# Down products of 19 routed chunks of a mixture-of-experts layer summed with the model dimension on the partitions

## The chip, the cores and the metric

One Trainium2 chip, 8 cores. Each core runs the same program on one sequence of the batch (512 tokens, 256 features); the cores exchange nothing. The metric is the device time in microseconds of the slowest core.

## What is computed

One layer: a state-space (Mamba-2 style) block, then a mixture-of-experts block, each between layer norms with a residual. The change touches only the second block:

```python
probs = softmax(h @ router_w.T); top_vals, top_idx = top_k(probs, 4)
comb = zeros(N, 16) with the 4 normalised top_vals          # N = 512 tokens, 16 experts
g = einsum('nh,ehi->eni', h, w_gate); u = einsum('nh,ehi->eni', h, w_up)      # i = 176
y = einsum('eni,eih->enh', silu(g) * u, w_down)
routed = einsum('enh,ne->nh', y, comb)
shared = silu(h @ sh_gate) * (h @ sh_up) @ sh_down                            # 704 wide
out = x + layernorm(routed + sigmoid(h @ sh_gate_w) * shared)
```

Every expert is computed for every token, and the weights `comb` (12 of 16 of them zero for a token) scale the hidden values before the down product. So `routed` is one matrix product over all 16 x 176 = 2816 hidden rows.

## The kernel before

All matrix products of this block keep fp32 accuracy by splitting each operand into a high part in the reduced fp32r format and the low rest, and summing three products (high by high, high by low, low by high). TensorE is given `lhsT` (the stationary operand, loaded into the array) and a moving operand whose columns stream past it.

The hidden rows are cut into chunks of 128: 6 shared ones and 22 routed ones. A step `s` of the list `STEPS` (L45) handles one chunk: shared chunks twice, once for each half of the tokens (steps 0 to 11), then the routed chunks on all 512 tokens (steps 12 to 33, `FIRST_ROUTED` is 12). A routed step goes like this:

- **SyncE** loads the raw weights (`load_raw`, L295) and, from a scratch tensor in DRAM, the expert weight of each token spread over the rows of the chunk (`load_spread`, L312). Its queue is in order; the spread loads begin only when the router's result `comb_t` has been turned by TensorE (`turn_comb`, L1318) and stored.
- **ScalarE** makes the high part of the weights (`high_weights`, L523), **GpSimd** the low part (`low_weights`, L373).
- **TensorE**, `up(s)` (L1252): 6 matmuls of 512 columns for the gate (weights stationary, the 512 tokens moving), then 6 for the up projection, through the helper `three` (L1036 to L1040).
- **ScalarE** `silu_gate` (L571), **VectorE** `hidden` (L943: times the spread, times the up projection), **ScalarE** `hidden_high` (L583), **VectorE** `hidden_low` (L961). The result is the hidden tile `h` with hidden rows on the partitions and 512 tokens in the free dimension; it carries the names `seg_hi` and `seg_lo` in the profile, since it reuses their memory.
- **TensorE**, `down(s, qs)` (L1285): for each of 4 token tiles `q`, three matmuls with the 128 tokens of `h` stationary and the 256 columns of the down weights moving (L1297 to L1299). The 4 results, tokens on the partitions, stay in 4 PSUM banks (`out_cols(q)`, banks 6, 0, 5 and 2) and accumulate over all steps.

TensorE's order is written out by hand (L1349 on): `up(s)` and then `down(s - 2)`. The last three steps are different: `up(33)` has no down behind it; then, for token tiles 0 to 2, the downs of steps 31 and 32 run, then `down(33)` of tiles 0 to 2 (each counts up `out_filled`), and then all three steps for tile 3.

The shared sum is gated per token: `gate_shared(i)` (L933) on VectorE multiplies two tiles of it (`shared_cols`, banks 6 and 5) by `sg` and writes them to `out_cols`, after step 11 for tiles 0 and 1 and after step 12 for tiles 2 and 3. Tiles 1 and 3 land in banks 0 and 2, which the router used before, so TensorE first runs one dummy product over each (`mark`, L1325, behind `up(8)` and `up(12)`) so that later matmuls add to what VectorE wrote. The downs of step 12 wait for the gating.

At the end VectorE takes the statistics of each tile as it is filled (`final_stats`, L1008, `final_norm`, L1012), GpSimd the power, ScalarE subtracts the mean, VectorE adds the residual, and SyncE stores.

## Time and profile before

| | |
|---|---|
| device time, median of 3 runs | 185.47 us (185.44 to 186.03) |
| device time of the profiled execution | 185.21 us |
| its span, slowest core (core 4) | 183.4 us |
| spans of the 8 cores | 180.6 to 183.4 us |
| PE (TensorE matmul) busy | 171.9 us, 94% |
| DVE (VectorE) busy | 109.1 us, 59% |
| ACT (ScalarE) busy | 89.5 us, 49% |
| POOL (GpSimd) busy | 83.3 us, 45% |

The device time of a run is about 1.8 us longer than the span of its slowest core. A matmul is pipelined, so its recorded duration (395 ns for 512 columns) is longer than its share of the engine; what a matmul costs in a full stream is the distance from its start to the start of the next. A plain fp32 matmul leaves two matmul records for a call (L1163: 16 calls, 32 records), an fp32r matmul and a transpose leave one. Stages of core 4 in the span: state-space block to about 56 us, shared steps from there to about 80 us, routed steps to 178 us, and the last norm and stores.

### The profile page before, as it was taken

The page shows a single profiled execution, that of the slowest core. Times are in us where ns is not written, and L with a number is a line of the kernel's source. Part 1 is how long each engine was busy: PE and PEld are TensorE (multiplying, and loading weights), DVE is VectorE, ACT ScalarE, POOL GpSimd, SP SyncE. Part 2 cuts the span into 40 slices and gives each one's busy share as a digit, 9 for nine tenths or more (in the row PEclk, how much of TensorE's full clock was granted, in tenths as well). Part 3 has the DMA queues.
Part 4 walks back from the last instruction along what each step waited for, and adds up shares of the span by engine and source line. Part 5 has one row for each costly group of instructions (what it writes and reads, how often), then busy time and mean ns, then how long its engine had stood idle before and what let it go on. Part 6 is the DMA issues. An engine that isn't in the chain of part 4 may idle for free.

```text
span 183.4 us, 2896 instructions; the slowest of 8 cores (180.6 to 183.4 us)
## 1 busy us (share of the span) xinstructions
PE 171.9 (94%) x1032; PEld 146.8 (80%) x1032; DVE 109.1 (59%) x245; ACT 89.5 (49%) x158; POOL 83.3 (45%) x73
## 2 busy tenths in 40 slices
PE   5989998998999999999979999999999999999980
PEld 4667766886779999998768888888888888888870
DVE  0569886778776657832647675554454444555564
ACT  3364979961753364372163654444444444442231
POOL 2248399756839600074056465444444444440012
PEclk9999999999999999999999999999999999999998
DMA  4870700000431420009937789865545665120003
GB/s 121 201 218 0 255 6 0 2 0 15 119 99 54 120 89 0 5 7 71 306 128 229 185 194 220 148 162 158 165 153 167 175 171 148 65 61 2 0 0 114
DMA packets 11199, 19.87 MB, mean 108 GB/s; under 512 B 1824, under 2 KB 4512, under 8 KB 11184
## 3 DMA queue, kind: packets, MB, share of 16 engines
q1 hardware_dynamic: 10752, 19.53, 39.6%
q10 hardware_dynamic: 432, 0.15, 0.4%
q8 instruction: 8, 0.13, 0.3%
q14 instruction: 7, 0.06, 0.1%
HBM read 19.12 MB, written 0.56 MB: 107 GB/s over the span
## 4 chain that ended last, share of the span: by engine, by line
PE 69%; DVE 10%; DMA 8%; ACT 5%; issue 3%; POOL 1%; SPq 1%; POOLq 1%; DVEq 0%
PE bank L1038 13%; PE bank L1039 13%; PE bank L1040 13%; PE bank L1297 6%; PE bank L1298 6%; PE bank L1299 6%; DMA win_raw<-in_moe 5%; PE bank L1208 4%; DVE conv L693 3%; DMA x_in<-in_x 2%; PE bank L1148 2%; ACT conv L464 1%; SPq L317 1%; PE bank L1163 1%; PE bank L1191 1%
## 5 line engine op out<-in xcount | busy, mean ns | idle before, releaser
L375 POOL TENSOR_TENSOR w_lo<-win_raw,w_hi 128x768 fp32r<-128x768 f32 x15 | 28.0, 1868 | 34.7 <-ACT w_hi L530 34.1
L591 ACT ACTIVATE seg_hi<-bank 128x512 fp32r<-128x512 f32 (+2 forms) x34 | 17.8, 522 | 47.5 <-DVE bank L953 46.5
L375 POOL TENSOR_TENSOR win_lo<-win_raw,win_hi 128x768 fp32r<-128x768 f32 (+1 forms) x13 | 23.5, 1805 | 26.7 <-ACT win_hi L530 26.1
L1038 PE MATMUL bank<-xt_hi,win_hi 128*128 128x512 f32 (+2 forms) x84 | 30.6, 364 | 1.4 <-DVE bank L953 1.1
L950 DVE TENSOR_TENSOR weighted<-bank,spread 128x512 f32<-128x512 f32 x22 | 15.2, 692 | 26.7 <-ACT bank L581 23.0
L965 DVE TENSOR_TENSOR seg_lo<-bank,seg_hi 128x512 fp32r<-128x512 f32 (+2 forms) x34 | 20.3, 597 | 18.1 <-ACT seg_hi L591 17.9
L1039 PE MATMUL bank<-xt_lo,win_hi 128*128 128x512 f32 (+2 forms) x84 | 29.9, 356 | 0.0
L1040 PE MATMUL bank<-xt_hi,win_lo 128*128 128x512 f32 (+2 forms) x84 | 29.9, 356 | 0.0
L1038 PE MATMUL bank<-xt_hi,w_hi 128*128 128x512 f32 (+1 forms) x72 | 26.1, 363 | 0.7 <-DVE xt_lo L846 0.4
L1039 PE MATMUL bank<-xt_lo,w_hi 128*128 128x512 f32 (+1 forms) x72 | 25.7, 357 | 0.0
L1040 PE MATMUL bank<-xt_hi,w_lo 128*128 128x512 f32 (+1 forms) x72 | 25.7, 357 | 0.0
L953 DVE TENSOR_TENSOR bank<-weighted,bank 128x512 f32<-128x512 f32 (+2 forms) x34 | 20.4, 601 | 6.2 <-PE bank L1040 3.3
L1038 PEld LDWEIGHTS bank<-xt_hi,win_hi 128*128 128x128 f32 (+1 forms) x84 | 15.4, 183 | 4.4 <-POOL win_lo L375 1.3
L581 ACT ACTIVATE bank<-bank 128x512 f32<-128x512 f32 x22 | 12.9, 584 | 11.5 <-PE bank L1040 11.5
L1040 PEld LDWEIGHTS bank<-xt_hi,win_lo 128*128 128x128 f32 (+1 forms) x84 | 15.4, 183 | 2.6
L1039 PEld LDWEIGHTS bank<-xt_lo,win_hi 128*128 128x128 f32 (+1 forms) x84 | 15.4, 183 | 1.9
L1298 PE MATMUL bank<-w_lo,seg_hi 128*128 128x256 f32 x60 | 17.0, 283 | 0.0
L1297 PE MATMUL bank<-w_hi,seg_hi 128*128 128x256 f32 x60 | 16.9, 282 | 0.0
L1299 PE MATMUL bank<-w_hi,seg_lo 128*128 128x256 f32 x60 | 16.9, 281 | 0.0
L1038 PEld LDWEIGHTS bank<-xt_hi,w_hi 128*128 128x128 f32 x72 | 13.5, 188 | 2.8 <-issue 1.0
L1040 PEld LDWEIGHTS bank<-xt_hi,w_lo 128*128 128x128 f32 x72 | 13.5, 188 | 2.1
L1297 PE MATMUL bank<-win_hi,seg_hi 128*128 128x256 f32 (+1 forms) x52 | 15.0, 289 | 0.1
(172 smaller groups left out, 338.8 us busy)
## 6 DMA issues: line engine op xcount, KB each, us to landing
win_raw<-in_moe SPq DMA_DIRECT2D x27, 384.0 KB, 4.2
spread<-comb_scratch SPq DMA_DIRECT2D x8, 256.0 KB, 4.5
spread<-comb_scratch SPq DMA_DIRECT2D x4, 224.0 KB, 3.8
spread<-comb_scratch SPq DMA_DIRECT2D x4, 192.0 KB, 4.5
spread<-comb_scratch SPq DMA_DIRECT2D x4, 160.0 KB, 3.8
x_in<-in_x SPq DMA_DIRECT2D x2, 256.0 KB, 4.8
win_raw<-in_W_in SPq DMA_DIRECT2D x2, 256.0 KB, 7.1
win_raw<-in_W_in SPq DMA_DIRECT2D x1, 512.0 KB, 8.6
```

Of the source, the lines that this page charges most:

```text
L375: nc.gpsimd.tensor_tensor(w_lo[slot_of(c)][:, w_cols(c)], raw[c % RAW_SLOTS][:, w_cols(c)], f32(w_hi[slot_of(c)][:, w_cols(c)]), ALU.subtr ...
L581: nc.scalar.activation(p_g[b][:], p_g[b][:], ACT.Silu).then_inc(sem("silu_g_done"), 1)
L591: nc.scalar.activation(h_hi[s % H_SLOTS][rows, cols], hidden_bank(s)[rows, cols], ACT.Copy).then_inc(sem("h_hi_done"), 1)
L950: nc.vector.tensor_tensor(weighted[b][:], p_g[b][:], spread[r % SPREAD_SLOTS][:], ALU.mult).then_inc(sem("weighted_done"), 1)
L953: nc.vector.tensor_tensor(hidden_bank(s)[rows, cols], weighted[b][rows, cols], hidden_bank(s)[rows, cols], ALU.mult).then_inc(sem("hidden_ ...
L965: nc.vector.tensor_tensor(h_lo[s % H_SLOTS][rows, cols], hidden_bank(s)[rows, cols], f32(h_hi[s % H_SLOTS][rows, cols]), ALU.subtract).the ...
L1038: nc.tensor.matmul(dst, lh, rh, start=start, stop=False)
L1039: nc.tensor.matmul(dst, lh, rl, start=False, stop=False)
L1040: return nc.tensor.matmul(dst, ll, rh, start=False, stop=stop)
L1297: nc.tensor.matmul(dst, hh[:, tokens(q)], hi, start=(s == (0, EARLY)[q // PAIR] and q % PAIR == 0), stop=False, skip_group_check=True)
L1298: nc.tensor.matmul(dst, hh[:, tokens(q)], lo, start=False, stop=False, skip_group_check=True)
L1299: last = nc.tensor.matmul(dst, hl[:, tokens(q)], hi, start=False, stop=(s in (EARLY - 1, FIRST_ROUTED - 1, len(STEPS) - 1)), skip_group_ch ...
```

## The change

Steps 12 to 30, the first 19 routed ones, get another down product, `down_wide`: the 128 x 128 blocks of the down weights are stationary (two of them, `k` = 0 and 1, for the 256 features) and the 512 tokens of `h` move. Each such step is 6 matmuls of 512 columns in place of 12 of 256 columns, and the sum lies features on the partitions in two PSUM banks (`p_wide`, banks 0 and 2). When `down(30)` is done, ScalarE copies both banks to SBUF (`keep_wide`, just before its part of step 33; the tile `wide_sum` reuses `conv`, fp32). TensorE turns them back per token tile with plain fp32 matmuls against the identity, adding to `out_cols(q)` (`turn_wide`: 2 calls of 128 columns for each of 4 tiles), just before the downs of steps 31 and 32 for that tile. Steps 31, 32 and 33 keep the old down product.

Banks 0 and 2 are busy until `keep_wide` is through, so both dummy products (`mark`) move to the middle of `up(33)`, between its gate and its up half, and wait for the copies. The gating of the shared sum is cut into four: tiles 0 and 2 behind steps 18 and 19 on VectorE, tiles 1 and 3 ahead of VectorE's part of step 33. The first wide down waits for the router's use of banks 0 and 2 instead of for the gating.

```diff
@@ -43,6 +43,9 @@
 FIRST_ROUTED = 2 * SHARED_CHUNKS
+LAST_STEP = len(STEPS) - 1
+LAST_WIDE = LAST_STEP - 3
@@ -227,6 +230,7 @@
         spread = [alloc(f"spread{i}", [P, SEQ]) for i in range(SPREAD_SLOTS)]
+        wide_sum = conv[:, 0:KD, :]
         centred_out = x_norm
@@ -246,6 +250,7 @@
         p_out = [bank[6], bank[0], bank[5], bank[2]]
+        p_wide = [bank[0], bank[2]]
         p_logit, p_logit_tok, p_comb = bank[2], bank[0], bank[2]
@@ -622,7 +627,15 @@
                 route_rows(1)
+                def keep_wide():
+                    act.wait_ge(sem("down_done"), LAST_WIDE + 1)
+                    for k in range(KD):
+                        nc.scalar.activation(wide_sum[:, k, :], p_wide[k][:], ACT.Copy).then_inc(sem("wide_kept"), 1)
                 for s in range(EARLY, len(STEPS)):
+                    if s == LAST_STEP:
+                        keep_wide()
                     silu_gate(s)
@@ -930,14 +943,13 @@
-                def gate_shared(i):
-                    dve.wait_ge(sem("down_done"), SHARED_CHUNKS if i == 0 else FIRST_ROUTED)
+                def gate_shared(q):
+                    dve.wait_ge(sem("down_done"), SHARED_CHUNKS if q < PAIR else FIRST_ROUTED)
                     dve.wait_ge(sem("sg_done"), 1)
-                    dve.wait_ge(sem("bank_marked"), i + 1)
-                    for q in range(i * PAIR, (i + 1) * PAIR):
-                        last = nc.vector.tensor_scalar(out_cols(q), shared_cols(q), sg[:, q:q + 1], None, ALU.mult)
-                    last.then_inc(sem("shared_gated"), 1)
+                    if q % PAIR:
+                        dve.wait_ge(sem("bank_marked"), q // PAIR + 1)
+                    nc.vector.tensor_scalar(out_cols(q), shared_cols(q), sg[:, q:q + 1], None, ALU.mult).then_inc(sem("shared_gated"), 1)
@@ -989,8 +1001,11 @@
                 after = {EARLY + 1: match, EARLY + 2: combine}
-                gated_after = {FIRST_ROUTED - 1: 0, FIRST_ROUTED: 1}
+                gated_after = {FIRST_ROUTED + 6: 0, FIRST_ROUTED + 7: PAIR}
                 for s in range(EARLY, len(STEPS)):
+                    if s == LAST_STEP:
+                        for i in range(2):
+                            gate_shared(i * PAIR + 1)
                     if s in before:
@@ -1291,13 +1306,30 @@
                         dst = shared_cols(q) if c < SHARED_CHUNKS else out_cols(q)
-                        if s == FIRST_ROUTED and q % PAIR == 0:
-                            pe.wait_ge(sem("shared_gated"), q // PAIR + 1)
                         nc.tensor.matmul(dst, hh[:, tokens(q)], hi, start=(s == (0, EARLY)[q // PAIR] and q % PAIR == 0), stop=False, skip_group_check=True)
                         nc.tensor.matmul(dst, hh[:, tokens(q)], lo, start=False, stop=False, skip_group_check=True)
-                        last = nc.tensor.matmul(dst, hl[:, tokens(q)], hi, start=False, stop=(s in (EARLY - 1, FIRST_ROUTED - 1, len(STEPS) - 1)), skip_group_check=True)
+                        last = nc.tensor.matmul(dst, hl[:, tokens(q)], hi, start=False, stop=(s in (EARLY - 1, FIRST_ROUTED - 1, LAST_STEP)), skip_group_check=True)
                     return last
+                def down_wide(s):
+                    c = STEPS[s][0]
+                    hi, lo = w_hi[slot_of(c)], w_lo[slot_of(c)]
+                    hh, hl = h_hi[s % H_SLOTS], h_lo[s % H_SLOTS]
+                    pe.wait_ge(sem("h_lo_done"), s + 1)
+                    if s == FIRST_ROUTED:
+                        pe.wait_ge(sem("centred_done"), 1)
+                        pe.wait_ge(sem("comb_t_done"), 1)
+                    for k in range(KD):
+                        w = slice(D_OFF + k * P, D_OFF + (k + 1) * P)
+                        last = three(p_wide[k][:], hi[:, w], lo[:, w], hh, hl, s == FIRST_ROUTED, s == LAST_WIDE)
+                    return last
+                def turn_wide(q):
+                    pe.wait_ge(sem("shared_gated"), QS)
+                    for k in range(KD):
+                        nc.tensor.matmul(out_cols(q)[:, k * P:(k + 1) * P], wide_sum[:, k, tokens(q)], ident[:], start=False, stop=False, skip_group_check=True)
@@ -1322,13 +1354,11 @@
-                def mark(i):
-                    if i == 0:
-                        pe.wait_ge(sem("centred_done"), 1)
-                    else:
-                        pe.wait_ge(sem("comb_t_done"), 1)
-                    nc.tensor.matmul(out_cols(i * PAIR + 1), rows_r[0][:], xt_hi[:, 0, 0:D_MODEL], start=True, stop=True).then_inc(sem("bank_marked"), 1)
+                def mark():
+                    pe.wait_ge(sem("wide_kept"), KD)
+                    for i in range(2):
+                        nc.tensor.matmul(out_cols(i * PAIR + 1), rows_r[0][:], xt_hi[:, 0, 0:D_MODEL], start=True, stop=True).then_inc(sem("bank_marked"), 1)
@@ -1337,14 +1367,14 @@
-                after_up = {0: rest_of_scan, EARLY + 2: lambda: mark(0), FIRST_ROUTED: lambda: mark(1)}
-                amid_up = {EARLY: turn_logits, EARLY + 4: turn_comb}
+                after_up = {0: rest_of_scan}
+                amid_up = {EARLY: turn_logits, EARLY + 4: turn_comb, LAST_STEP: mark}
...
                     half = STEPS[s][1]
-                    down(s, range(QS) if half is None else range(half * PAIR, (half + 1) * PAIR)).then_inc(sem("down_done"), 1)
-                last_up = len(STEPS) - 1
+                    last = down_wide(s) if half is None else down(s, range(half * PAIR, (half + 1) * PAIR))
+                    last.then_inc(sem("down_done"), 1)
                 for s in range(len(STEPS)):
@@ -1354,20 +1384,23 @@
                         turn_x2(1)
-                    if s >= 2 and s not in (EARLY, last_up):
+                    if s >= 2 and s not in (EARLY, LAST_STEP):
                         down_all(s - 2)
...
+                def down_before_last(q):
+                    turn_wide(q)
+                    down(LAST_STEP - 2, [q])
+                    down(LAST_STEP - 1, [q])
                 for q in range(QS - 1):
-                    down(last_up - 2, [q])
-                    down(last_up - 1, [q])
+                    down_before_last(q)
                 for q in range(QS - 1):
-                    down(last_up, [q]).then_inc(sem("out_filled"), 1)
+                    down(LAST_STEP, [q]).then_inc(sem("out_filled"), 1)
                 q = QS - 1
-                down(last_up - 2, [q])
-                down(last_up - 1, [q])
-                down(last_up, [q]).then_inc(sem("out_filled"), 1)
+                down_before_last(q)
+                down(LAST_STEP, [q]).then_inc(sem("out_filled"), 1)
 # ---- launch: one sequence to each core; the host only lays the arrays out ----

```

## Rows read from the trace of the kernel before

**Rows 1.** The page, part 1: busy time, share of the span and instructions.
```profile
PE 171.9 (94%) x1032; PEld 146.8 (80%) x1032; DVE 109.1 (59%) x245; ACT 89.5 (49%) x158; POOL 83.3 (45%) x73
```

**Rows 2.** Spans and granted TensorE clock of the cores.
```profile
core 0: 180.6 us, clock 0.991
...
core 4: 183.4 us, clock 0.995
```

**Rows 3.** Stages of core 4: us, busy by engine, granted clock, DMA share, GB/s.
```profile
94.00:171.00 77.00, 76.51 (x434) 66.77 (x435) 41.09 (x63) 35.77 (x57) 33.90 (x19) 1.00 0.54 144
```

**Rows 4.** Timeline of PE: start, us, engine, line, tiles [idle before <- releaser].
```profile
93.12 0.28 PE L1299 MATMUL bank<-w_hi,seg_lo 128*128 128x256 f32 x1
94.49 0.47 PE L1038 MATMUL bank<-xt_hi,win_hi 128*128 128x512 f32 x1 [1.09 <-DVE bank L953]
...
128.37 0.40 PE L1038 MATMUL bank<-xt_hi,win_hi 128*128 128x512 f32 x1
...
131.17 0.28 PE L1297 MATMUL bank<-win_hi,seg_hi 128*128 128x256 f32 x1
...
170.62 0.39 PE L1038 MATMUL bank<-xt_hi,win_hi 128*128 128x512 f32 x1
```

**Rows 5.** Line of the marks (ns min/median/max, first and last start), then the timeline.
```profile
L1331 PE MATMUL bank<-xt_hi,rows_r x2: 280/282/284, 74.9 to 84.7; 128*128 128x256 f32 x2
...
77.90 0.60 PE L1322 MATMUL bank<-ident,comb 128*16 128x128 f32 x4
...
91.55 0.85 ACT L530 ACTIVATE win_hi<-win_raw 128x768 fp32r<-128x768 f32 x1 [2.12 <-DMA win_raw<-in_moe]
```

**Rows 6.** Timeline of PE: fp32 products of 128 columns, alone and beside fp32r.
```profile
29.13 0.66 PE L1143 MATMUL bank<-ident,conv 128*128 128x128 f32 x4
...
29.86 0.39 PE L1091 MATMUL bank<-seg_lo,later_r 128*128 128x512 f32 x1
...
33.94 1.06 PE L1163 MATMUL bank<-mix,xs 128*128 128x128 f32 x8
34.93 0.71 PE L1148 MATMUL bank<-ce,state 64*128 64x128 f32 x4
35.57 0.50 PE L1090 MATMUL bank<-seg_hi,later_r 128*128 128x512 f32 x1
35.91 0.40 PE L1091 MATMUL bank<-seg_lo,later_r 128*128 128x512 f32 x1
```

**Rows 7.** The lines of both kinds: ns min/median/max, first and last start.
```profile
L1143 PE MATMUL bank<-ident,conv x16: 272/273/328, 29.1 to 42.3; 128*128 128x128 f32 x16
...
L1163 PE MATMUL bank<-mix,xs x32: 275/275/348, 31.8 to 48.7; 128*128 128x128 f32 x32
```

**Rows 8.** Timeline: ScalarE's 512-column pass and the next; VectorE's two gatings.
```profile
90.07 0.87 DVE L939 TENSOR_SCALAR bank<-bank,sg 128x256 f32<-128x256 f32 x2
...
127.93 0.60 ACT L591 ACTIVATE seg_hi<-bank 128x512 fp32r<-128x512 f32 x1 [1.62 <-DVE bank L953]
...
128.43 0.84 ACT L530 ACTIVATE w_hi<-win_raw 128x768 fp32r<-128x768 f32 x1
```

**Rows 9.** Timeline of step 33 and the end of TensorE's work.
```profile
173.68 0.70 DVE L953 TENSOR_TENSOR bank<-weighted,bank 128x512 f32<-128x512 f32 x1 [0.17 <-PE bank L1040]
...
175.04 0.69 DVE L965 TENSOR_TENSOR seg_lo<-bank,seg_hi 128x512 fp32r<-128x512 f32 x1 [0.67 <-ACT seg_hi L591]
...
175.45 0.27 PE L1299 MATMUL bank<-w_hi,seg_lo 128*128 128x256 f32 x1
175.78 0.39 PE L1297 MATMUL bank<-win_hi,seg_hi 128*128 128x256 f32 x1
176.01 0.28 PE L1298 MATMUL bank<-win_lo,seg_hi 128*128 128x256 f32 x1
...
177.80 0.86 DVE L1010 BATCH_NORM_STATS2 stf<-bank 128x6 f32<-128x256 f32 x2
...
177.91 0.28 PE L1299 MATMUL bank<-win_hi,seg_lo 128*128 128x256 f32 x1
```

## The prediction

> **What bounds the kernel now.** I read the page first: TensorE is busy 94% of the span, no other engine over 60% [rows 1]. Then the cores: spans from 180.6 to 183.4 us at a mean granted clock of 0.99 [rows 2], which is the upper level, 2.4 GHz, nearly all the time; the clock is not what tells them apart. The sum is made for core 4, the slowest. Then the stages: from 94 to 171 us, which holds the routed steps 15 to 32, TensorE is busy 76.5 of 77 us at a granted clock of 1.00, and VectorE, the next, 41 [rows 3]. So in that stage only the stream of TensorE counts.
>
> Two numbers come out of the timeline of PE [rows 4]. `up(15)` starts at 94.49 and `up(33)` at 170.62: 18 periods of one up and one down product in 76.13 us, 4.229 us each. In one of them the up product goes from 128.37 to 131.17, 2.80 us for 12 matmuls of 512 columns, 0.233 us each; the rest of the mean period, 4.229 - 2.80 = 1.43 us, is the down product: 12 matmuls of 256 columns, 0.119 each.
>
> There are two stalls. Ahead of `up(15)` TensorE is through with its last matmul at 93.12 + 0.12 = 93.24 and goes on at 94.49: 1.25 us [rows 4]. It is a chain that starts in TensorE itself: the turned router result (77.90), the store, the spread loads, behind them in SyncE's queue the raw weights, ScalarE's pass over them at 91.55 after 2.12 us idle until that DMA landed, and behind it in ScalarE's order the silu of step 13 [rows 5]. The second stall is at the end: the downs of steps 31 and 32 are through at 175.45 + 0.12 = 175.57, `down(33)` starts at 175.78 and takes 0.23 instead of 0.12 to its second matmul, because the low part of `h` of step 33 (175.04, 0.69 long) is the last thing it needs. Together 0.21 + 0.11 = 0.32 us [rows 9].
>
> **Part 1, the wide down product.** The columns streamed don't change: 12 x 256 = 6 x 512. What changes is the number of matmuls, and with it only what each costs beside its columns. A matmul of 512 columns, high part stationary, is what the up product issues, so I take its 0.233 us: 6 x 0.233 = 1.40 against 1.43, a gain of 0.03 us a step. Of the 19 steps, the down of step 12 lies ahead of the stall at 93.24 and gains nothing there; 18 count: 18 x (4.229 - 2.80 - 1.40) = 0.53 us less. Everything else in those steps has slack.
>
> By the Trainium skill (TensorE: Matmul & The Clock Gate, section Back-to-back issue gap) a warm matmul of N columns takes N/2.4 + 2.5 ns, 109.2 for 256 columns and 215.8 for 512; as an estimate from that page the wide form would gain 12 x 109.2 - 6 x 215.8 = 15.6 ns a step, 0.28 us in 18 steps. The rows have 119 and 233 ns, so I go by them; by the page the sum would be 0.25 us higher.
>
> **Part 2, the marks.** Two matmuls of 256 columns, 0.12 us each, now stand in the middle of `up(33)`, where TensorE is the bound: 0.24 us more. What their old places give back: the one behind `up(8)` (74.9 us) stood ahead of the router's turn at 77.90, from which the whole chain to the first stall hangs, so that chain and the end of the stall come 0.12 us earlier. The one behind `up(12)` (84.7 us) only lengthens the stall [rows 5]. Net 0.12 us more. On a core without that stall it would be 0.
>
> **Part 3, the copies and the wait for them.** ScalarE's two copies stand ahead of its silu of step 33, and TensorE's marks wait for them; behind the marks in TensorE's queue stands all the rest of its work. In the times of before: `down(30)` ends its stream at 170.62, its last result comes some 0.16 later (0.395 long, 0.233 apart), and ScalarE, whose pass over step 32 ends at about the same time, can start at 170.78. A pass over 128 x 512 takes 0.60 us and the next one starts 0.50 behind it [rows 8], so both are through at 171.9. The gate half of `up(33)` is through at 170.62 + 1.40 = 172.02 [rows 4]. So nobody waits, but with only 0.1 us to spare. I take 0. The upper bound is two passes of the 768-column kind at 0.84 [rows 8]: through at 172.46, 0.44 us of wait.
>
> **Part 4, the gating.** Tiles 0 and 2 behind steps 18 and 19: one VectorE operation of 0.44 us each (half of 0.87, [rows 8]), and VectorE is busy 41 of 77 us there [rows 3]: nothing. Tiles 1 and 3 are ahead of step 33 in VectorE's queue and wait for the marks: result of the first at about 172.02 + 0.28 = 172.30, both gated at 173.2. The weighting of step 33, 0.7 us like VectorE's other passes of 512 columns, then ends at 173.9; the product behind it waits for the up half, 0.24 later by the marks, 173.92 instead of 173.68 [rows 9]. So the low part of `h` is ready at 175.73 + 0.24 = 175.97. The cover for it: TensorE is through with `up(33)` at 173.41 + 0.24 = 173.65 (173.41 being 170.62 + 2.79) and then has three turns and 18 matmuls, to 177.3 by part 5. The second stall is gone, with 1.3 us to spare: 0.32 us less. What is late next is TensorE's own stream. Taking the gating out of steps 11 and 12 brings nothing, as the stall behind them hangs on the DMA.
>
> **Part 5, turning back.** 8 plain fp32 calls of 128 columns, 16 records, all on TensorE after `up(33)`, and nothing hides them. The nearest row is the same kind at the same size: 8 records in 1.06 us, the last 0.275 long: (1.06 - 0.275) / 7 = 0.112 us each [rows 6, 7]. 16 x 0.112 = 1.79 us. Such a group can open with a longer record, 0.348 instead of 0.275 [rows 7]; there are four groups: 0.29. For going back to fp32r the rows say two things. Behind the transposes at 29.13 the last of four starts at 29.13 + 0.66 - 0.27 = 29.52, 0.11 and 0.233 later it is 29.86, and the second fp32r matmul does start at 29.86: nothing lost [rows 6, 7]. Behind the products of L1148 the same distance is 0.34 (35.57 to 35.91) instead of 0.233: 0.11 lost, but those use 64 rows of the array and stand 0.16 apart [rows 6]. I take nothing, as the turns use all 128 rows like the first, and keep 4 x 0.11 = 0.43 for the bound. Together 2.08 us, between 1.79 and 2.51.
>
> **Part 6, the tail.** The statistics of the last tile start at 177.80 + 0.43 = 178.23, and TensorE's last result is there at 177.91 + 0.28 = 178.19 [rows 9]. Both are equal now; with TensorE later, the tail follows it one to one.
>
> **Sum.** -0.53 + 0.12 + 0 - 0.32 + 2.08 = +1.35 us. The profiled execution has 185.21 us (span 183.4, 1.8 around it), which gives 186.56. The median of the runs shown is 185.47; with the same addition it is 186.8 us, 0.7% slower, and that is my forecast. Its own bounds: with no opening cost and both old marks given back, 1.35 - 0.29 - 0.12 = +0.94 (186.4); with the loss on going back and half of the wait of part 3, 1.35 + 0.43 + 0.22 = +2.0 (187.5).
>
> **Rivals.**
> - fp32 beside fp32r is dearer: 0.16 us a record as at 34.93 to 35.57, and 0.11 at each return [rows 6]. 16 x 0.048 + 0.43 = 1.2 more: 188.0. For it: it is the only plain fp32 group with fp32r right behind. Against: 64 rows, not 128. Chance 0.14.
> - The wait takes the place of the stall: the copies are late by part 3's bound, +0.44: 187.2. For it: 0.1 us of margin. Against: every 512-column pass took 0.60. Chance 0.08.
> - Faster: the wide matmuls stream better than the up product's. Its place is the 18 x 6 matmuls of part 1; it decides from 0.233 - 1.35/108 = 0.221 us a matmul down. The fastest stream in the rows is that of the transposes, whose four records take 0.66 us, the last 0.27 and the opening one 0.055 more than the rest: (0.66 - 0.27 - 0.055) / 3 = 0.11 apart [rows 6, 7]. It can't be carried over, but if two of them were the price of 512 columns, 0.22, then 108 x 0.013 = 1.4 us go and the result is 185.4, level; a little below that, at 0.215, it is 0.3% faster, 184.9. The Trainium skill (the same section) puts a stream of loads and matmuls at about 131 ns for 512 columns; as an estimate from that page, 18 x 6 x 0.102 = 11 us less. The trace disagrees: its up products are such a stream and stand 233 ns apart. Chance 0.03.
> - No difference: the first stall isn't there on the core that ends last. The raw weights landed in time on the fastest cores (180.6 us, [rows 2]); if they do so everywhere, 1.25 us go and the second mark's 0.12 comes back: +1.35 - 1.37, 185.5. Against: nothing in the change touches these loads but by 0.12 us. Chance 0.06.
> - The change doesn't do what it says: the products against the identity run as transposes do, one record a call [rows 7]. 8 x 0.11 + 0.29 = 1.17 instead of 2.08: +0.44, 185.9, still within 0.3%. Against: the call is a plain matmul. Chance 0.03.
>
> **How the numbers follow.** 0.66 for the forecast, the rest as above. A measurement of this kernel can tell about 0.3% (0.56 us) from no change. Slower: 0.66 + 0.14 + 0.08 = 0.88. Within: 0.06 + 0.03 = 0.09. Faster: 0.03. The range from 186.0 to 188.1 takes in the forecast's bounds and the two slower rivals, and leaves out about 0.12 and the tails.
>
> **What would show it.** Periods of 4.20 us from `up(15)` to `up(33)`, 18 of them 0.5 us shorter together; PE rows of L1039's kind in place of L1298's; 16 fp32 records of about 0.11 in four groups, TensorE's last matmul some 1.35 us later than 177.91; no idle time before `down(33)`; and the marks starting right behind the gate half. I am wrong if the wide matmuls don't stand 0.233 apart, if a gap over 0.1 us opens at the marks or around the turns, or if VectorE's step 33 comes later than TensorE's three tiles.

## The result and the profile after

The changed kernel takes 186.63 us (median of 20 runs) against 185.71 of the kernel before, measured beside it in 20 runs. The ratio is 1.0051, with a 95% interval of 1.0036 to 1.0067: 0.95 us slower, between 0.67 and 1.24. In two of the changed kernel's 20 runs (202.2 and 204.4 us) the cores of one die showed a lower granted clock; such runs enter no ratio here or below.

The profiled execution has 186.98 us, its span 185.2 us, on core 0. Its page, parts 1 and 2, beside [rows 1]:

```profile
span 185.2 us, 2704 instructions; the slowest of 8 cores (181.2 to 185.2 us)
PE 172.1 (93%) x934; PEld 142.1 (77%) x934; DVE 109.0 (59%) x245; ACT 90.5 (49%) x160; POOL 83.5 (45%) x73
...
PEclk9999999999999999999999999999999999999998
```

TensorE has 98 matmul records fewer (19 x 6 = 114 less, 16 more for the turns), is busy as long as before, and stays at its upper clock. The spans of the cores, beside [rows 2]: cores 3, 5 and 7 are without the stall ahead of `up(15)` (181.2 to 181.6 us), core 1 nearly so (182.8), and the other four have it (183.7 to 185.2):

```profile
core 0: 185.2 us, clock 0.996
...
core 3: 181.5 us, clock 0.997
core 4: 183.9 us, clock 0.999
```

The timeline of TensorE on core 0 (start, us, engine, line; L1053 to L1055 are the three products of `three`, L1309 to L1311 those of `down`, L1361 the marks, L1332 the turns), beside [rows 4] and [rows 9]:

```profile
95.18 0.47 PE L1053 MATMUL bank<-xt_hi,win_hi 128*128 128x512 f32 x1 [0.53 <-DVE bank L965]
...
128.73 0.39 PE L1053 MATMUL bank<-xt_hi,win_hi 128*128 128x512 f32 x1
...
131.29 0.39 PE L1055 MATMUL bank<-xt_hi,win_lo 128*128 128x512 f32 x1
131.52 0.39 PE L1053 MATMUL bank<-seg_hi,win_hi 128*128 128x512 f32 x1
131.75 0.40 PE L1054 MATMUL bank<-seg_lo,win_hi 128*128 128x512 f32 x1
...
132.91 0.39 PE L1053 MATMUL bank<-xt_hi,w_hi 128*128 128x512 f32 x1
...
171.70 0.39 PE L1055 MATMUL bank<-xt_hi,win_lo 128*128 128x512 f32 x1
171.93 0.46 PE L1361 MATMUL bank<-xt_hi,rows_r 128*128 128x256 f32 x2
172.22 0.40 PE L1053 MATMUL bank<-xt_hi,win_hi 128*128 128x512 f32 x1
...
173.63 0.60 PE L1332 MATMUL bank<-ident,conv 128*128 128x128 f32 x4
173.99 0.37 PE L1309 MATMUL bank<-w_hi,seg_hi 128*128 128x256 f32 x1
174.19 0.28 PE L1310 MATMUL bank<-w_lo,seg_hi 128*128 128x256 f32 x1
...
179.58 0.28 PE L1311 MATMUL bank<-win_hi,seg_lo 128*128 128x256 f32 x1
```

Three stretches are to be read here. From `up(15)` at 95.18 to the first mark at 171.93 there are 330 matmuls of 512 columns and no idle time: 0.2326 us each, so a period of 18 takes 4.186 us where it took 4.229. The 18 periods gain 0.77 us. Not all of that is in the wide product. Taken apart over the whole stage, the down product goes from 1.429 to 1.396 us and the up product, in which nothing was changed, from 2.796 to 2.788 (means over the steps of core 4 before and of core 0 after; the other cores have the same within 0.001). One period is in the rows: 128.73 to 131.52 is the up product, 131.52 to 132.91 the wide one. The two marks take 0.29 us (171.93 to 172.22). A group of turns takes 0.36 us to the first down behind it, and that down 0.20 us to the next one instead of the 0.12 it needs: 0.45 us with the part that the record of the first down shows too early, 1.80 us for four groups. Measured from the start of `up(33)` (here 171.93 - 6 x 0.2326 = 170.53) to the start of the last matmul, the end takes 9.05 us; before it took 177.91 - 170.62 = 7.29. It is 1.76 us longer, and -0.77 + 1.76 - 0.12 for the first mark's old place is +0.87 us, beside 0.95 measured.

The two profiled executions lie further apart than that, 185.21 and 186.98 us. Most of the rest is the time at which `up(15)` starts, 94.49 before and 95.18 here. It isn't put down to the change: in a second profile of the changed kernel (185.88 us) the slowest core, core 6, starts it earlier than the kernel before did:

```profile
94.06 0.47 PE L1053 MATMUL bank<-xt_hi,win_hi 128*128 128x512 f32 x1 [2.00 <-DVE bank L965]
```

VectorE on the same core, step 33 and the statistics (L952 the gating, L962 and L965 `hidden`, L977 `hidden_low`, L1025 the statistics):

```profile
172.41 0.88 DVE L952 TENSOR_SCALAR bank<-bank,sg 128x256 f32<-128x256 f32 x2 [0.93 <-PE bank L1361]
173.20 0.68 DVE L962 TENSOR_TENSOR weighted<-bank,spread 128x512 f32<-128x512 f32 x1
173.91 0.69 DVE L965 TENSOR_TENSOR bank<-weighted,bank 128x512 f32<-128x512 f32 x1
175.27 0.69 DVE L977 TENSOR_TENSOR seg_lo<-bank,seg_hi 128x512 fp32r<-128x512 f32 x1 [0.66 <-ACT seg_hi L596]
...
179.90 0.43 DVE L1025 BATCH_NORM_STATS2 stf<-bank 128x6 f32<-128x256 f32 x1 [0.44 <-PE bank L1311]
```

ScalarE's copies, from its timeline, and TensorE's line of the marks (ns min/median/max, first and last start, then what its idle time ended with). The third view is the timeline of TensorE's weight loads (PEld), those of the marks:

```profile
170.74 1.09 ACT L634 ACTIVATE conv<-bank 128x512 f32<-128x512 f32 x2
```

```profile
L1361 PE MATMUL bank<-xt_hi,rows_r x2: 280/308/337, 171.9 to 172.1; 128*128 128x256 f32 x2
its engine sat idle before it (us, times) until:
  ACT conv L634: 0.2, 1
```

```profile
171.88 0.30 PEld L1361 LDWEIGHTS bank<-xt_hi,rows_r 128*128 128x128 f32 x2 [0.21 <-ACT conv L634]
```

The copies end at 171.83, the marks start at 171.93. The low part of step 33 is ready at 175.96, and TensorE comes to `down(33)` only at 177.1: the second stall of before is gone. The last tile's statistics now wait 0.44 us for TensorE, where VectorE came to them without a gap before.

### The profile page after: what moved, and what is told of

Same layout as the page of the kernel before. It is cut to its first block, busy times and chain, and to the rows that moved or that the text cites. A ratio compares the mean times of both kernels' runs of the same rounds, so it can differ in the third digit from the quotient of the medians.

```text
span 185.2 us, 2704 instructions; the slowest of 8 cores (181.2 to 185.2 us)
## 1 busy us (share of the span) xinstructions
PE 172.1 (93%) x934; PEld 142.1 (77%) x934; DVE 109.0 (59%) x245; ACT 90.5 (49%) x160; POOL 83.5 (45%) x73
## 4 chain that ended last, share of the span: by engine, by line
PE 66%; DVE 12%; DMA 8%; ACT 5%; issue 4%; POOL 1%; SPq 1%; POOLq 1%; DVEq 0%
PE bank L1053 17%; PE bank L1054 16%; PE bank L1055 16%; DMA win_raw<-in_moe 5%; PE bank L1223 4%; DVE conv L706 3%; DMA x_in<-in_x 3%; PE bank L1163 2%; ACT conv L469 1%; PE bank L1309 1%; SPq L322 1%; PE bank L1311 1%; PE bank L1178 1%; PE bank L1310 1%; DVE bank L965 1%
## 5 line engine op out<-in xcount | busy, mean ns | idle before, releaser
L1053 PE MATMUL bank<-xt_hi,win_hi 128*128 128x512 f32 (+2 forms) x84 | 30.6, 364 | 0.9 <-DVE bank L965 0.5
L977 DVE TENSOR_TENSOR seg_lo<-bank,seg_hi 128x512 fp32r<-128x512 f32 (+2 forms) x34 | 20.3, 597 | 18.2 <-ACT seg_hi L596 17.9
L962 DVE TENSOR_TENSOR weighted<-bank,spread 128x512 f32<-128x512 f32 x22 | 15.2, 692 | 26.2 <-ACT bank L586 20.8
L1055 PE MATMUL bank<-xt_hi,win_lo 128*128 128x512 f32 (+2 forms) x84 | 29.9, 356 | 0.0
L1053 PE MATMUL bank<-xt_hi,w_hi 128*128 128x512 f32 (+1 forms) x72 | 26.2, 363 | 1.5 <-DVE bank L965 1.1
L1055 PE MATMUL bank<-xt_hi,w_lo 128*128 128x512 f32 (+1 forms) x72 | 25.6, 356 | 0.0
L965 DVE TENSOR_TENSOR bank<-weighted,bank 128x512 f32<-128x512 f32 (+2 forms) x34 | 20.4, 601 | 5.5 <-PE bank L1055 2.7
L1053 PEld LDWEIGHTS bank<-xt_hi,win_hi 128*128 128x128 f32 (+1 forms) x84 | 15.4, 183 | 4.4 <-POOL win_lo L380 0.9
L1055 PEld LDWEIGHTS bank<-xt_hi,win_lo 128*128 128x128 f32 (+1 forms) x84 | 15.3, 183 | 2.7
L1053 PEld LDWEIGHTS bank<-xt_hi,w_hi 128*128 128x128 f32 x72 | 13.5, 188 | 4.0 <-issue 1.9
L1055 PEld LDWEIGHTS bank<-xt_hi,w_lo 128*128 128x128 f32 x72 | 13.5, 188 | 2.1
L1054 PEld LDWEIGHTS bank<-xt_lo,w_hi 128*128 128x128 f32 x72 | 13.6, 189 | 1.9
L535 ACT ACTIVATE w_hi<-win_raw 128x768 fp32r<-128x768 f32 x15 | 12.5, 838 | 0.0
L535 ACT ACTIVATE win_hi<-win_raw 128x768 fp32r<-128x768 f32 (+1 forms) x13 | 10.7, 825 | 1.5 <-DMA win_raw<-in_moe 1.5
L706 DVE SCALAR_TENSOR_TENSOR conv<-bank,small,conv 128x511 f32<-128x511 f32 (+2 forms) x15 | 10.6, 742 | 1.2 <-ACT conv L469 1.0
```

Of the source, the lines that this page charges most:

```text
L535: nc.scalar.activation(w_hi[slot_of(c)][:, w_cols(c)], raw[c % RAW_SLOTS][:, w_cols(c)], ACT.Copy).then_inc(sem("w_hi_done"), 1)
L706: last = nc.vector.scalar_tensor_tensor(conv[:, m, back:], p_x[m][:, 0:SEQ - back], tap, conv[:, m, back:], ALU.mult, ALU.add)
L962: nc.vector.tensor_tensor(weighted[b][:], p_g[b][:], spread[r % SPREAD_SLOTS][:], ALU.mult).then_inc(sem("weighted_done"), 1)
L965: nc.vector.tensor_tensor(hidden_bank(s)[rows, cols], weighted[b][rows, cols], hidden_bank(s)[rows, cols], ALU.mult).then_inc(sem("hidden_ ...
L977: nc.vector.tensor_tensor(h_lo[s % H_SLOTS][rows, cols], hidden_bank(s)[rows, cols], f32(h_hi[s % H_SLOTS][rows, cols]), ALU.subtract).the ...
L1053: nc.tensor.matmul(dst, lh, rh, start=start, stop=False)
```

## The experiments

All comparisons below are ratios to the kernel before, timed on the same chip beside it. Rows are of one core of the profiled execution. "The last stretch" is the time from the start of `up(33)` to the start of TensorE's last matmul. Read from the records on all 8 cores it is 7.29 to 7.30 us before and 9.00 to 9.04 in the changed kernel (9.05 above, by rounded figures).

### Is the end TensorE's stream? The turns left out, and the wide product alone

```diff
                     pe.wait_ge(sem("shared_gated"), QS)
-                    for k in range(KD):
-                        nc.tensor.matmul(out_cols(q)[:, k * P:(k + 1) * P], wide_sum[:, k, tokens(q)], ident[:], start=False, stop=False, skip_group_check=True)
```

> The changed kernel without the 8 products that turn the wide sum back (the routed share of 19 chunks is missing from the output; all waits stay). Main theory, TensorE's stream sets the end: the trace of the changed kernel has 4 x 0.45 us of turns, so 1.80 us go, but their cover for the low part of step 33 goes too. That part is ready at 175.96 in the changed kernel's times, TensorE would be through with the downs of steps 31 and 32 at 173.63 + 2.14 = 175.8, so about 0.3 us of stall come back: 1.5 us less than the changed kernel, 0.55 us less than before, -0.3%. Rival 1, the turns cost what the prediction said (2.08 us): 1.8 us less, 0.85 less than before, -0.5%. Rival 2, VectorE's delayed part of step 33 or the tail sets the end, not TensorE: under 0.5 us less than the changed kernel, still slower than before.

Measured: 0.9977 (0.9964 to 0.999), 0.4 us less than before, 1.4 us less than the changed kernel (which was timed apart; the version with all turns in one group, timed beside this one, is 1.45 us above it). The last stretch is 7.60 us, 1.4 less. The stall is back, in the timeline of TensorE (core 4):

```profile
174.58 0.27 PE L1311 MATMUL bank<-w_hi,seg_lo 128*128 128x256 f32 x1
174.93 0.38 PE L1309 MATMUL bank<-win_hi,seg_hi 128*128 128x256 f32 x1
175.15 0.28 PE L1310 MATMUL bank<-win_lo,seg_hi 128*128 128x256 f32 x1
```

174.58 + 0.12 to 174.93, and 0.22 instead of 0.12 behind it: 0.33 us, as in the kernel before. So 1.80 us of turns went and 0.33 came back. The main theory's -0.3% is inside the interval; 1.80 without the stall (-0.5%) is not, and with a time below that of before neither VectorE's step 33 nor what follows TensorE sets the end (rival 2).

For the wide product alone the copies, the marks and their waits were taken out too:

```diff
-                    if s == LAST_STEP:
-                        keep_wide()
...
-                amid_up = {EARLY: turn_logits, EARLY + 4: turn_comb, LAST_STEP: mark}
+                amid_up = {EARLY: turn_logits, EARLY + 4: turn_comb}
...
-                    nc.vector.tensor_scalar(out_cols(q), shared_cols(q), sg[:, q:q + 1], None, ALU.mult).then_inc(sem("shared_gated"), 1)
+                    nc.vector.tensor_scalar(shared_cols(q), shared_cols(q), sg[:, q:q + 1], None, ALU.mult).then_inc(sem("shared_gated"), 1)
```

> The wide down product alone: no copies, no marks, no turns (the routed share of 19 chunks is missing; the gating of tiles 1 and 3 writes in place in the shared banks). Main theory: periods of 4.187 instead of 4.229 us, 18 x 0.042 = 0.76 us less, and the first mark's 0.12 on a core with the stall ahead of up(15) (both marks, 0.24, on a core without): 0.9 us less than before on the slow cores, -0.5%; the end of TensorE's work as before. Rival, the wide form gains only what the prediction took, 0.53 us: -0.65 us, -0.35%. Rival, nothing at all is gained in the stream: -0.1%.

Measured: 0.9967 (0.9952 to 0.9982), 0.6 us less than before. The 0.9 us of the main theory is at the edge of the interval and the 0.65 us of the rival in its middle; the time can't tell them apart. The trace can: on core 7 the 336 matmuls from `up(15)` take 78.18 us, 0.2327 each, the same stream as in the changed kernel. That something is gained in the stream is shown by both. The last stretch is 7.30 us again, as before.

### What does a wide step gain, and do the turns cost the same elsewhere?

```diff
-LAST_WIDE = LAST_STEP - 3
+LAST_WIDE = LAST_STEP - 13
+TURN = LAST_WIDE + 3
```

with `keep_wide`, the marks and the gating of tiles 1 and 3 at step `TURN` (23), and all turns ahead of `down(21)`.

> 9 wide steps (12 to 20) instead of 19; copies, marks, gating of tiles 1 and 3 and turns ten steps earlier, around up(23), the output complete. Main theory, each wide step is worth 0.042 us and the turns cost 1.80 us wherever TensorE is the bound: against the changed kernel 10 x 0.042 = 0.42 us are lost and 0.3 us of stall ahead of down(33) come back: 0.75 us slower than the changed kernel, 1.65 us slower than before, +0.9%. Rival, a wide step is worth 0.016 us (the estimate from the Trainium skill's formula): 0.5 us slower than the changed kernel. Rival, the turns are only dear at the end, where nothing runs beside them: not slower than the changed kernel. The trace tells: periods of steps 24 to 33 of 4.23 us, of steps 15 to 22 of 4.19.

Measured: 1.0126 (1.011 to 1.0141), 2.3 us slower than before, where 1.65 was expected. The timelines of ScalarE and TensorE on core 0 (the other cores wait as long) show what was missed:

```profile
127.25 0.84 ACT L536 ACTIVATE w_hi<-win_raw 128x768 fp32r<-128x768 f32 x1
127.99 1.08 ACT L635 ACTIVATE conv<-bank 128x512 f32<-128x512 f32 x2
```

```profile
128.33 0.39 PE L1056 MATMUL bank<-xt_hi,win_lo 128*128 128x512 f32 x1
129.12 0.50 PE L1362 MATMUL bank<-xt_hi,rows_r 128*128 128x256 f32 x2 [0.40 <-ACT conv L635]
```

In the middle of the stage ScalarE still splits weights; its pass of 0.84 us stands ahead of the copies, and TensorE waits from 128.56 to 129.12, 0.56 us. The room for the copies is there in the changed kernel only because the weights have ended by step 33. With the wait the sum is 1.65 + 0.56 = 2.2 us. The rest is as the main theory had it: periods of 4.19 us up to step 23 ((129.12 - 0.56 - 93.61 - 1.40) / 8) and of 4.23 behind it (134.06 to 172.09 is 9 periods, 4.226 each), and 16 turn records in 1.79 us.

### Does an fp32 group cost something of its own beside fp32r?

```diff
+                for q in range(QS):
+                    turn_wide(q)
+
                 def down_before_last(q):
-                    turn_wide(q)
```

> The changed kernel with all 8 turns in one group behind up(33) instead of four groups of two between fp32r matmuls. Main theory, from the changed kernel's trace: a group takes 0.45 us whatever stands beside it, nothing is paid for a change between fp32 and fp32r: the same time as the changed kernel within 0.1 us, one group of 1.80 us. Rival, the opening cost of the prediction (0.07 us a group) or a cost of going back (0.09 us, the distance of the first downs behind a group): 0.2 to 0.3 us less than the changed kernel, and a group clearly under 1.80 us.

Measured: 1.0054 (1.0041 to 1.0068), like the changed kernel (1.0051, timed apart). TensorE on core 5:

```profile
172.76 1.95 PE L1332 MATMUL bank<-ident,conv 128*128 128x128 f32 x16
174.46 0.37 PE L1309 MATMUL bank<-w_hi,seg_hi 128*128 128x256 f32 x1
174.67 0.28 PE L1310 MATMUL bank<-w_lo,seg_hi 128*128 128x256 f32 x1
```

From 172.76 to 174.67, less 0.12 for the first down, it is 1.79 us for 16 records, 0.112 each, in one group or in four. Nothing is paid for opening or for going back, and the last stretch is 9.03 to 9.05 us, as in the changed kernel. The longer first record that the prediction took its opening cost from stands behind idle time, in the timeline of the kernel before (core 4):

```profile
31.80 1.13 PE L1163 MATMUL bank<-mix,xs 128*128 128x128 f32 x8 [0.57 <-issue]
```

The same group at 33.94, behind a busy TensorE, takes 1.06 [rows 6].

### The two queues that the change is moved past: the marks' old places and the copies

Eight more dummy products stand in front of the mark behind `up(8)` (`i` = 0), or of the one behind `up(12)` (`i` = 1), in the kernel before:

```diff
+                    for _ in range(8 if i == 0 else 0):
+                        nc.tensor.matmul(out_cols(i * PAIR + 1), rows_r[0][:], xt_hi[:, 0, 0:D_MODEL], start=True, stop=True)
```

> The kernel before with 8 more dummy products of 256 columns in front of the mark behind up(8), 8 x 0.119 = 0.95 us of TensorE ahead of the router's turn. Main theory, the stall ahead of up(15) ends when a chain ends that hangs on TensorE's turn of the router's result (turn, store, spread, raw weights): every core is 0.95 us later, +0.5%. Rival, the stall ends when the DMA lands, whatever TensorE does: the slow cores absorb the 0.95 us, the time stays the same within 0.1%, and the stall is 0.95 us shorter.

> The same 8 dummy products behind up(12) instead, between the router's turn and the stall. Main theory: the cores with the stall absorb them (stall 0.95 us shorter, up(15) at the same time), only the cores without it are 0.95 us later, and these stay under the others: the time of the slowest core is the same as before within 0.2%. Rival, the stall isn't absorbed since TensorE is the bound on every core: +0.5%.

Measured: early 1.0045 (1.002 to 1.007), late 0.9988 (0.9964 to 1.0013). The store of the router's result, in the timeline of core 5's queue, first in the early kernel and then in the late one:

```profile
80.08 0.34 SPq L309 DMA_DIRECT2D comb_scratch<-comb_t  x1
```

```profile
78.98 0.34 SPq L309 DMA_DIRECT2D comb_scratch<-comb_t  x1
```

The store stands 1.1 us apart (0.95 of it the 8 products); one core alone differs by up to 1 us between executions, but the mean over the 8 cores is 79.47 in the early kernel, 78.36 in the late one and 78.39 before. The products ahead of the router's turn push the chain and every core, 0.8 us in the time (0.4 to 1.3); those behind it are absorbed by the first stall. So a mark's old place behind `up(8)` should give its 0.12 us back and the one behind `up(12)` nothing on the cores that end last, as part 2 had it; 0.12 us by itself is below what a run can show.

Then the copies, each made twice, the useful ones last:

```diff
-        wide_sum = conv[:, 0:KD, :]
+        wide_sum = conv[:, 0:2 * KD, :]
...
                     for k in range(KD):
+                        nc.scalar.activation(wide_sum[:, KD + k, :], p_wide[k][:], ACT.Copy)
+                    for k in range(KD):
                         nc.scalar.activation(wide_sum[:, k, :], p_wide[k][:], ACT.Copy).then_inc(sem("wide_kept"), 1)
```

> The changed kernel with each of ScalarE's two copies of the wide sum made twice, the useful ones last: wide_kept comes 2 x 0.50 = 1.0 us later. Main theory, from the changed kernel's trace: the copies end at 171.83 and the marks start at 171.93, a margin of 0.1 us; so the marks start about 0.9 us later and all of TensorE's rest moves with them: +0.9 us against the changed kernel, +0.5%, unless the silu of step 33, also behind the copies, makes it more. Rival, the marks' wait is covered by something else (the idle time ahead of the statistics): the same time as the changed kernel.

Measured: 1.0081 (1.0053 to 1.0109), 1.5 us slower than before; the changed kernel was 0.7 to 0.95 slower in its two measurements, so 0.55 to 0.8 us are added, with 0.9 inside the interval. TensorE on core 7:

```profile
171.40 0.39 PE L1057 MATMUL bank<-xt_hi,win_lo 128*128 128x512 f32 x1
172.55 0.50 PE L1363 MATMUL bank<-xt_hi,rows_r 128*128 128x256 f32 x2 [0.77 <-ACT conv L636]
```

171.40 + 0.23 to 172.55: the marks wait 0.92 us, and the last stretch is 10.01 us on every core, 0.97 more than in the changed kernel. There is next to no margin.

### Cheaper turns, and a version that beats both

```diff
-wide_sum[:, k, tokens(q)], ident[:], start=False, stop=False, skip_group_check=True)
+wide_sum[:, k, tokens(q)], ident[:], is_transpose=True, start=False, stop=False, skip_group_check=True)
```

> The changed kernel with its 8 turns issued as fp32 transposes (one record each) in the same places instead of plain fp32 products; a transpose overwrites, so the gated shared part is missing from the output. Main theory, TensorE's stream sets the end and a transpose of 128 columns takes 0.11 us: a group takes 0.22 instead of 0.45 us, 0.9 us less than the changed kernel, level with before within 0.1%. Rival, a transpose beside fp32r matmuls costs an opening of its own (0.055 us) and a return (0.1): 0.3 us less only.

Measured: 0.9986 (0.9966 to 1.0006), level with before. One thing in that expectation is not so: a transpose doesn't overwrite, it adds to what is in PSUM when it doesn't start a sum, so no part of the output was missing. TensorE on core 1:

```profile
172.42 0.38 PE L1332 MATMUL bank<-ident,conv 128*128 128x128 f32 x2
172.56 0.37 PE L1309 MATMUL bank<-w_hi,seg_hi 128*128 128x256 f32 x1
172.76 0.28 PE L1310 MATMUL bank<-w_lo,seg_hi 128*128 128x256 f32 x1
```

A group takes 172.42 to 172.76 less 0.12, 0.22 us instead of 0.45, and the last stretch 8.11 to 8.14 us, 0.9 less than in the changed kernel.

Next to the changed kernel itself, on one chip, with two more versions:

> The changed kernel itself once more, on the chip of the other three, so that they can be compared with it. Expected as measured: 0.5% slower than before.

> The changed kernel with its turns as transposes once more, beside the changed kernel. The transposes add to what is in PSUM instead of overwriting it, so the output is complete. Main theory, TensorE's stream: 4 x 0.22 = 0.9 us less than the changed kernel (0.23 instead of 0.45 us a group in the trace): level with before, -0.1%. Rival, the first result of 0.9986 was the low end of its noise and the gain is smaller: +0.2%.

> The turns of tiles 1 and 3, as transposes, take the place of the two marks in the middle of up(33) (the first one into each bank starts it), and VectorE adds the gated shared sum, kept in SBUF since steps 20 and 21, where it gated it before; tiles 0 and 2 are turned at their old places. Output complete. Main theory, TensorE's stream: the marks' 0.29 us go against the version with transposes and marks: 0.45 us less than before, -0.25% (-0.3 to -0.5 us). Rival, the chain through VectorE's step 33 becomes the bound, as 4 transposes (0.45 us) stand where 0.29 us of marks stood and the cover shrinks by 0.9 + 0.15 us: level with the version with transposes and marks.

> 18 wide steps (12 to 29); the turns, as 8 transposes into free halves of banks 0 and 2, in the middle of up(32), no marks at all; VectorE gates the shared sum into SBUF after steps 18 to 21 and joins it to the turned sum ahead of its step 32. Output complete. Main theory: against before -17 x 0.042 = -0.71, first mark -0.12, transposes 8 x 0.113 = +0.90, the end of TensorE's work as before with its 0.32 us of stall: +0.07 us, level with before. Rival, ScalarE's pass over the weights (0.84 us) stands ahead of the copies as in the run with nine wide steps, and TensorE waits 0.5 us for them: +0.6 us, +0.3%.

| kernel | median us | ratio to before | interval |
|---|---|---|---|
| before | 185.13 | | |
| changed | 185.90 | 1.0037 | 1.0013 to 1.0061 |
| turns as transposes | 185.07 | 0.9986 | 0.9956 to 1.0015 |
| transposes in place of the marks | 184.80 | 0.9973 | 0.9953 to 0.9993 |
| 18 wide steps, transposes in `up(32)` | 185.29 | 0.9985 | 0.9958 to 1.0011 |

The third version changes the marks into turns of tiles 1 and 3:

```diff
                     for i in range(2):
-                        nc.tensor.matmul(out_cols(i * PAIR + 1), rows_r[0][:], xt_hi[:, 0, 0:D_MODEL], start=True, stop=True).then_inc(sem("bank_marked"), 1)
+                        last = turn_wide(i * PAIR + 1)
+                    last.then_inc(sem("odd_turned"), 1)
```

with `start=(q % PAIR == 1 and k == 0)` in the transposes, and VectorE's `tensor_tensor(out_cols(q), out_cols(q), gated[...], ALU.add)` where it gated those tiles. It is the only one whose interval lies below 1: 0.5 us faster than before (0.1 to 0.9), though the times don't tell it from the version with transposes and marks. Its stream on core 1:

```profile
170.56 0.61 PE L1337 MATMUL bank<-ident,conv 128*128 128x128 f32 x4
170.92 0.48 PE L1059 MATMUL bank<-xt_hi,win_hi 128*128 128x512 f32 x1
...
177.03 0.28 PE L1317 MATMUL bank<-win_hi,seg_lo 128*128 128x256 f32 x1
```

From the start of `up(33)` (170.56 - 1.40) to the last matmul it takes 7.87 us, 0.58 more than before, against 0.77 gained ahead of it and 0.12 from the mark: -0.3 us by this sum, inside the interval. In the fourth version the last weights are split before the copies, and the transposes follow the gate half of `up(32)` at the usual distance; the rival there fell, and the level result stands. TensorE on core 2:

```profile
166.35 0.39 PE L1066 MATMUL bank<-xt_hi,w_lo 128*128 128x512 f32 x1
166.58 1.05 PE L1346 MATMUL bank<-ident,conv 128*128 128x128 f32 x8
```

## Why the prediction was right, and where it was off

The direction, the bound and the mechanism held; the size was forecast as +1.35 us and came out as +0.95 (0.67 to 1.24). That the time itself, 186.63, is within 0.2 us of the 186.8 forecast is in part luck: the kernel before, timed beside it, had 185.71 and not 185.47, and this covers 0.24 of the 0.40 us by which the change was oversized. By its steps:

- **The bound** (what bounds the kernel now) held: 76 us without idle time, and every edit of TensorE's stream behind `up(15)` moved the time, within its interval, by about its own length.
- **Part 1 was mis-sized**: 0.53 us were taken, the trace has 0.77. The step that failed is the 2.80 us that it kept for the up product. The down product was nearly right: 1.43 against 1.40 was forecast, 1.429 against 1.396 measured, 0.033 us a step where 0.029 was taken. But the up product between wide downs takes 2.788 us and not 2.796, on every core and in every run with wide steps; that is another 0.008 a step, and 18 x 0.008 is 0.15 of the 0.24 us missed. Most of the 0.008 lies at the first matmul behind the down product: 0.236 us to the next one before, 0.231 now. Why it does stays open. The Trainium skill gives a formula for the gap of an isolated warm matmul (TensorE: Matmul & The Clock Gate, section Back-to-back issue gap), from which 15.6 ns a step would follow, an estimate; in this stream the trace has 42 ns.
- **Part 2** held but for a trifle: the marks took 0.29 us instead of 0.24. What their old places give back is supported by the two runs with eight dummy products, not measured by itself.
- **Part 3** held with less room than thought. The copies ended 1.30 us after the start of `up(33)`, 1.28 was forecast. But the 0.1 us of spare wasn't there: the weight load of the first mark did wait 0.21 us for the copies, beside the last gate matmul. The first mark then takes 0.175 us to the second instead of 0.12, on all 8 cores, which is the 0.05 us more at the marks; and the doubled copies came through almost whole.
- **Part 4** held: the low part of step 33 came 5.43 us after the start of `up(33)` (5.35 forecast), with 1.1 us of cover. That this cover is the turns is shown by the run without them, in which 0.33 us of stall came back.
- **Part 5 was mis-sized**: 2.08 us were taken, 1.80 came. The 16 records cost 0.112 each as the row of the state-space block had it; the term that failed is the opening cost of 0.29 us. The longer first record of [rows 7] belongs to a group behind an idle TensorE (31.80 above); in a full stream, in one group or four, it isn't paid.
- **Part 6** held: the tail follows TensorE.

With the measured terms the sum is -0.77 - 0.12 + 0.29 - 0.32 + 1.80 = +0.88. Both misses, 0.24 and 0.28, went the same way. The sum lies just below the prediction's own lower bound for the change, +0.94, because part 1 had been given no bound. Of the rivals, the dearer fp32 group and the faster stream are refuted by the rows; the wait for the copies wasn't there in the changed kernel but appeared at once when the copies were moved to step 23; the rival that the turns run as transposes didn't come true (two records a call), but the same thing written into the kernel is what takes the loss away. That cores without the first stall would set the end didn't happen: core 0, the slowest, has it.

## What to carry to other kernels

Swapping operands so that fewer, wider matmuls stream the same columns gains only what a matmul costs beside its columns, here 0.04 us for six matmuls less, and whatever turns the result back is to be weighed against the sum of that over all steps. If the result must be turned, turn it by transposes that add into the sum, and let them do other jobs at the same place (starting a bank). A difference of a few hundredths of a microsecond a step should be read from the mean of the whole stage, and the product beside the changed one belongs into the sum: here it gave a fifth of the gain.

## What the runs showed of the hardware

- An fp32 transpose of 128 x 128 on TensorE adds to PSUM where it doesn't start a sum, and takes 0.11 us in one record; the plain fp32 product with the identity takes two records, 0.225 us.
- Going from fp32r to plain fp32 matmuls and back costs nothing: 1.79 us for 16 records in one group, 1.80 in four. The first fp32r record behind such a group is shown about 0.09 us too early, so the group is to be read to the second.
- At a granted clock of 1.00, with a weight load for every matmul (PEld x934 beside PE x934), matmuls of 512 columns stood 0.2326 us apart in a stream of their own. Beside products of 256 columns, twelve of 512 took 2.796 us (0.2330 each) and twelve of 256 took 1.429 (0.119 each). Two of 256 columns cost 0.238, one of 512 with the same columns 0.2326.
